# A mixture-of-experts kernel: one down product moved behind the last gate and up products, and output copies issued two at a time

## The diff under test

The down product of slot 132 (NS - 3), which stood in slot 133 between that slot's gate and up products and those of slot 134, now stands in slot 134 behind all gate and up products, ahead of the down product of slot 133. VectorE's scaling and adding of it (`total`) moves in the same way. The hardware loops over the last shared slots end one round of four slots earlier, as slots 131 to 134 have to be written out. The copies of the 21 early tiles go on two semaphores in turn, and each waits for the copy two before it.

```diff
-                count = (end - start - lead - 1) // per
+                count = (end - start - lead - 2) // per
                 loop(start + lead, count, per)
...
             pool.wait_ge(s_add, 16 * ET)
             for t in range(S1T):
-                pool.dma_start(out_rows[t], sum_tiles[t]).then_inc(s_oute, 16)
-            pool.wait_ge(s_oute, 16 * S1T)
+                if t >= 2:
+                    pool.wait_ge(s_oute[t % 2], 16 * (t // 2))
+                pool.dma_start(out_rows[t], sum_tiles[t]).then_inc(s_oute[t % 2], 16)
+            for b in range(2):
+                pool.wait_ge(s_oute[b], 16 * ((S1T + 1 - b) // 2))
...
# VectorE: the body under `if prev and prev.shared` is now total(prev), word for word
-                if prev and prev.shared:
+                if prev and prev.shared and prev.c != NS - 3:
+                    if prev.c == NS - 2:
+                        total(Slot(NS - 3))
+                    total(prev)
...
# TensorE: the body under `if prev` (L1332 to L1347) is now down(prev), word for word
-                if prev:
-                    e = expert_of(prev)
-                    pe.wait_ge(s_at, prev.n + 1)
...
+                if prev and prev.c != NS - 3:
+                    if prev.c == NS - 2:
+                        down(Slot(NS - 3))
+                    down(prev)
```

More of the change, by code:

```diff
@@ L250, in adaln_moe_kernel @@
         s_sum0, s_xr, s_accx = sems("s_sum0", "s_xr", "s_accx")
-        s_out, s_oute = sems("s_out0", "s_out1"), sem("s_oute")
+        s_out, s_oute = sems("s_out0", "s_out1"), sems("s_oute0", "s_oute1")
         s_pad0 = sem("s_pad0")
@@ L1105, in beside, with total @@
                     v.wait_ge(s_coef, 15)
+            def total(prev):
+                v.wait_ge(s_dn, prev.n + 1)
+                v.wait_ge(s_cy, prev.n + 1)
+                if prev.c == N2:
+                    v.wait_ge(s_pst[prev.tpar], 16 * (S1T // 2))
+                    V.tensor_scalar(acc[:, prev.tpar, :], p_y[prev.par], col(cy, prev.n), None, ALU.mult
+                                    ).then_inc(s_acc, 1)
+                else:
+                    if prev.half == 0:
+                        loads = prev.tq + 1 - (not prev.first and prev.tpar == S1T % 2)
+                        v.wait_ge(s_xin[prev.tpar], 16 * loads)
+                    else:
+                        v.wait_ge(s_acc, prev.k)
+                    V.scalar_tensor_tensor(out=acc[:, prev.tpar, :], in0=p_y[prev.par], scalar=col(cy, prev.n),
+                                           in1=acc[:, prev.tpar, :], op0=ALU.mult, op1=ALU.add).then_inc(s_acc, 1)
+                if prev.c == N2 + 2:
+                    v.wait_ge(s_xr, 16)
+                    v.wait_ge(s_acc, 2 * (S1T + 1))
+                    V.tensor_tensor(acc[:, S1T % 2, :], acc[:, S1T % 2, :], first_sum[:, :], ALU.add).then_inc(s_accx, 1)
             def slot(s, prev):
@@ L1300, in gate_up_low, with down @@
                 mm.then_inc(s_gu, 1)
+            def down(prev):
+                e = expert_of(prev)
+                pe.wait_ge(s_at, prev.n + 1)
+                if 2 <= prev.c < N1 + 2:
+                    pe.wait_ge(s_acc, prev.n - 1)
+                elif N1 + 2 <= prev.c < N2 + 2:
+                    pe.wait_ge(s_y, prev.n - 1 - N1)
+                elif prev.c >= N2 + 2:
+                    pe.wait_ge(s_acc, prev.n - 1 - ET)
+                parts = [(k, a_, b_) for k in range(KH) for a_, b_ in ((HI, HI), (HI, LO), (LO, HI))]
+                if prev.width == NARROW:
+                    parts = parts[:-3] + [(KH - 1, HI, HI), (KH - 1, LO, LO)]
+                for m, (k, a_, b_) in enumerate(parts):
+                    rows = HR if k == KH - 1 and not prev.shared else P
+                    mm = pe.matmul(p_y[prev.par], at[0:rows, prev.par, a_, k, :], weights(wd, prev, e, k, b_)[0:rows],
+                                   start=(m == 0), stop=(m == len(parts) - 1))
+                mm.then_inc(s_dn, 1)
             def slot(s, prev):
```

## The computation

```python
h      = x @ W.T + scaling * (x @ A[idx].T) @ B[idx].T
shared = silu(h @ Ws_gate) * (h @ Ws_up) @ Ws_down            # inner width 704
scores = softmax(h @ W_router);  the top 2 values -> combine[t, e]
y_e    = silu(h @ We_gate[e]) * (h @ We_up[e]) @ We_down[e]   # inner width 352, 8 experts
out    = x + shared + sum_e combine[t, e] * y_e
```

## Where the time went without the edit

| what | before |
|---|---|
| median of 3 runs | 1042.95 us (1042.66 to 1043.49) |
| profiled execution: its own time, span | 1047.41 us, 1045.6 us |
| TensorE busy | 1006.0 us (96%) |
| VectorE, ScalarE busy | 549.9 us, 552.5 us |
| mean granted clock of TensorE | 0.989 |
| copies out_dram<-sum_dram | 21, issued from 915.9 to 925.6 us; to landing 4.3 / 7.8 / 11.6 us (least, median, most) |
| stores out_dram<-acc | 11; to landing 2.0 / 2.0 / 9.0 us |
| DMA share, GB/s, 925.5 to 930.0 us | 0.99, 310 |
| DMA share, GB/s, 954.5 to 966.2 us | 0.19, 67 |
| granted clock 930.0 to 940.9 us, 940.9 to 946.0 us, 946.0 to 948.8 us | 1.00, 0.67, 1.00 |
| granted clock 1034.4 to 1039.3 us, 1039.3 to 1042.4 us | 1.00, 0.61 |

### One profiled run, no edit

How to read it: one execution, slowest core, us unless ns; L and a number is a source line. 1 busy time by engine, 2 the same in 40 slices (tenths; PEclk the granted TensorE clock), 3 DMA queues, 4 the chain that set the end, 5 groups by cost and what they waited for, 6 DMA issues and landing times.

```text
span 1045.6 us, 22579 instructions
## 1 busy us (share of the span) xinstructions
PE 1006.0 (96%) x7451; PEld 618.8 (59%) x7452; DVE 549.9 (53%) x1448; ACT 552.5 (53%) x779; POOL 315.2 (30%) x422
## 2 busy tenths in 40 slices
PE   4999999899999999999999999999999999989997
PEld 3566666455565566666666666666666666655554
DVE  6788887377676666563333333333333333454454
ACT  3777777443555554445555555555555555433332
POOL 1000002000787410024444444444444544230000
PEclk8999999999999999999999999999999999999998
DMA  6476677614254533125444444445444444482211
GB/s 177 157 235 232 222 230 238 216 47 159 49 150 130 125 119 108 52 63 84 85 81 80 81 87 83 80 80 85 85 81 80 82 88 71 70 283 69 72 60 41
DMA packets 67033, 120.69 MB, mean 115 GB/s; under 512 B 13608, under 2 KB 23992, under 8 KB 66456
## 3 DMA queue, kind: packets, MB, share of 16 engines
q0 software_dynamic: 19216, 46.31, 23.8%
q1 hardware_dynamic: 47768, 73.70, 22.3%
HBM read 75.93 MB, written 52.71 MB: 123 GB/s over the span
## 4 chain that ended last, share of the span: by engine, by line
PE 69%; DVE 15%; DMA 9%; ACT 4%; SPq 2%; issue 2%; POOL 0%; DVEq 0%; ACTq 0%
PE ps L1291 26%; PE ps L1345 21%; PE ps L1298 14%; DMA wu<-in_x_dram 5%; PE ps L1323 4%; PE ps L1179 3%; DVE wg L804 1%; DMA wd<-in_L_ffn_We_down_dram 1%; DVE small L765 1%; PE ps L1172 1%; DVE h L810 1%; DVE act L1112 1%; DVE wd L844 1%; ACT a L747 1%; DVE fsm L765 1%
## 5 line engine op out<-in xcount | busy, mean ns | idle before, releaser
L1291 PE MATMUL ps<-wg,ht 128*128 (+2 forms) x1080 | 325.2, 314 | 4.1 <-DMA ht<-ht_dram 4.1
L1291 PE MATMUL ps<-wu,ht 128*128 (+2 forms) x1080 | 325.1, 313 | 0.0
L1345 PE MATMUL ps<-wd,at 128*128 128x512 f16 (+2 forms) x1183 | 279.0, 380 | 5.3 <-ACT at L734 5.3
L1112 DVE SCALAR_TENSOR_TENSOR act<-ps,cu,act 128x352 f32<-128x352 f32 (+2 forms) x135 | 78.8, 584 | 354.5 <-ACT act L741 354.4
L1345 PEld LDWEIGHTS ps<-wd,at 128*128 128x128 f16 (+1 forms) x1183 | 112.9, 98 | 132.1 <-issue 10.5
L747 ACT ACTIVATE a<-act,fsm 128x352 f16<-128x352 f32 (+2 forms) x135 | 78.8, 584 | 181.6 <-DVE fsm L781 181.6
L734 ACT ACTIVATE at<-ps 128x768 f16<-128x768 f16 x135 | 109.4, 810 | 120.9 <-PE ps L1323 120.6
L1298 PE MATMUL ps<-wg,ht 128*128 (+2 forms) x540 | 163.0, 313 | 0.0
L1298 PE MATMUL ps<-wu,ht 128*128 (+2 forms) x540 | 163.0, 312 | 0.0
L1291 PEld LDWEIGHTS ps<-wg,ht 128*128 128x128 f16 x1080 | 105.9, 98 | 60.8 <-DMA ht<-ht_dram 4.6
L1291 PEld LDWEIGHTS ps<-wu,ht 128*128 128x128 f16 x1080 | 106.0, 98 | 56.0 <-issue 0.8
(11 more groups left out here) (198 smaller groups left out, 1080.0 us busy)
## 6 DMA issues: line engine op xcount, KB each, us to landing
wu<-in_x_dram SPq DMA_DIRECT2D x32, 256.0 KB, 4.4
h_dram<-h SPq DMA_DIRECT2D x32, 256.0 KB, 2.4
ht_dram<-hturn SPq DMA_DIRECT2D x32, 256.0 KB, 2.7
ht<-ht_dram SPq DMA_DIRECT2D x32, 256.0 KB, 3.3
acc<-in_x_dram SPq DMA_DIRECT2D x21, 256.0 KB, 2.8
sum_dram<-acc SPq DMA_DIRECT2D x21, 256.0 KB, 2.5
out_dram<-sum_dram POOLq DMA_DIRECT2D x21, 256.0 KB, 7.8
sum_dram<-in_x_dram POOLq DMA_DIRECT2D x12, 256.0 KB, 6.7
```

The lines of the kernel that those rows point to most:

```text
L1112: V.scalar_tensor_tensor(out=act[:, w_], in0=p_u[s.par][:, w_], scalar=col(cu, s.n), in1=act[:, w_], op0=ALU.mult, op1=ALU.mult).then_inc( ...
L1291: pe.matmul(dst[s.par][:, 0:s.width], ht[:, s.hpar, HI, k, :], weights(w, s, e, k, wh), start=(k == 0 and wh == HI), stop=False)
L1345: mm = pe.matmul(p_y[prev.par], at[0:rows, prev.par, a_, k, :], weights(wd, prev, e, k, b_)[0:rows], start=(m == 0), stop=(m == len(parts) ...
```

## Timing with the edit

New time over old: 0.9925, so faster.

| what | before | after |
|---|---|---|
| median of 5 runs, same chip | 1042.95 us (1042.40 to 1044.35) | 1035.89 us (1034.78 to 1038.15) |
| ratio, 95% interval | | 0.9925 [0.9906, 0.9945] |
| profiled execution: its own time, span | 1047.41 us, 1045.6 us | 1036.55 us, 1034.8 us |
| TensorE busy | 1006.0 us | 1001.3 us |
| mean granted clock | 0.989 | 0.995 |

The kernel is 0.75% faster [0.55%, 0.94%]. The medians differ by 7.1 us; the ratio, taken over 1042.95 us, puts the new time at 1035.1 us.

The account below looks back on a forecast made before the run. The prediction took TensorE, busy for 96% of the span, as the bound. It summed -5.9 (idle time and low clock near 937 us) + 0.3 (rest of it) - 0.2 (end) = -5.8 us, so 1037.2 us; range 1035.4 to 1040.2.

Parts of the forecast that it names:

- the term for the end of the kernel: From slot 133 on: TensorE idles about 1.7 us there, the moved product fills the 1.65 us gap; net -0.2 us.
- The loss of 0.3 us that was allowed for a rest of the hole: Near the first late store: of 5.9 us of idle time and low clock, 0.3 us was expected to stay.
- The hole is worth 5.9 us, and pacing closes it: Near 937 us: 4.07 us idle and 1.84 us low clock go, as the store lands in 3 to 4 us.
- The wait in SyncE's queue passes the burst on to TensorE: At the first late store, 9.00 us: sum load waits, rows' load behind it takes 3.33 us more, TensorE idles 4.07 us.
- Moving the down product doesn't bring the last gate and up products forward: Slot 133: taking out 1.73 us leaves TensorE idle about 1.7 us; filling the later 1.65 us gap is 0.1 us too much.
- a second low clock in slot 133's new idle time: Near the end: the new idle time may lower the clock earlier; no separate size, within the end's -0.2 us.

## Afterwards

### Why the prediction was right in its main part, and too small

The main cause of the gain is the pacing of the 21 copies. In the kernel before they went out in one burst that filled the DMA for some 20 us (share 0.99, 310 GB/s, between 925.5 and 930 us), and the first store of a late tile was issued behind them and took 9.00 us. SyncE's queue waited for that store before it issued the load of the sum, and the load of the transposed rows that TensorE wanted stood behind. TensorE idled for 4.07 us and then ran 16 matmuls at low clock, 1.84 us longer: together, the hole. The stretch around it, from the first gate matmul of slot 115 to that of slot 121, took 40.66 us before and 34.75 us after the change, 5.91 us less, and 34.75 us as well in a kernel with the 21 copies left out.

The step that failed is the term for the end of the kernel. It was put at -0.2 us and measured -1.24 us, of which 1.12 us is the clock of the last down product. The loss of 0.3 us that was allowed for a rest of the hole didn't come either.

Point by point:

- **The hole is worth 5.9 us, and pacing closes it.** Right in mechanism and size: the 4.07 us of idle time and the 1.84 us of low clock are the 5.91 us by which the two traces differ there. The prediction let the store land after 3 to 4 us and the rows just when TensorE wants them. In the full change the store took 2.4 us and the rows landed 1.7 us before the matmul that uses them (927.58 + 4.2 against 933.50). In the two kernels that were paced with the slots in their old order the store took 3.84 and 3.5 us, and the rows came 0.92 us late, which left 1.1 us of the hole, and in time. So a rest comes in some executions and not in others; whether the slot order matters to it isn't known.
- **The wait in SyncE's queue passes the burst on to TensorE.** This the prediction had, and it held. With the whole burst kept and only the rows' load moved ahead of the load of the sum, the stretch took 35.70 us, 5.0 us less. That doesn't split the 5.9 us into a share of the wait and a share of the burst: without the copies and with the old queue order the whole 5.91 us were gone as well. The hole needs both, the late store and the load that stands behind it, and taking away either removes most of it.
- **Moving the down product doesn't bring the last gate and up products forward.** Nearly right. TensorE idled for 1.49 us in slot 133, the last but one, where 1.7 us had been expected, and the last transposes began 13.15 us after the start of slot 133 instead of 13.28 us (1028.24 - 1015.09 and 1037.93 - 1024.65): 0.13 us earlier, not 0.1 us late.
- **The end at -0.2 us: this term was mis-sized.** From the first gate matmul of slot 133 on, the end took 19.71 us instead of 20.95 us. The last down product took 1.91 us at a granted clock of 1.00, instead of 3.03 us at 0.61, which is 1.12 of the 1.24 us. The prediction named this effect and then set it off against a second low clock in slot 133's new idle time. That did not come: the granted clock stayed at 1.00 through the 1.49 us of idle time there. At equal clock the new order is worth only 0.15 to 0.22 us (19.71 us, against 19.86 us without the copies and 19.87 and 19.93 us with the old order and useless matmuls in the gap).
- **What keeps the clock up at the end is probably the filled gap; eight single executions suggest it and don't prove it.** In the four kernels with 1.65 us of idle time ahead of the last transposes, the last down product took 3.03 us (the kernel before), 3.30 us (pacing alone), 3.42 us (the rows' load moved) and 1.91 us (no copies). In the four with that gap filled, by the moved product or by seven useless matmuls in the old order, it took 1.91 or 1.92 us each time. So the clock fell in three of four with the gap open and in none of four with it filled. The one at full clock with an open gap means that the gain of 1.1 us is not there in every execution, or needs something more: it is also the only one of the four in which TensorE had not waited for the rows some 95 us earlier. No run separates these two.
- **The sum.** Forecast -5.9 + 0.3 - 0.2 = -5.8 us; the two stretches of the traces give -5.91 - 1.24 = -7.15 us. The medians gave -7.1 us, to 1035.89 us, inside the range of 1035.4 to 1040.2 us; by the ratio, 0.9925, the time is 1035.1 us, just below it. The range was drawn too tightly on the fast side: the allowed loss of 0.3 us didn't come, and the end gave 1.0 us more than forecast.

Of TensorE's clock the trace shows two levels: matmuls of 384 columns took 0.33 us, and 0.53 us behind the hole where the granted clock was 0.51. The Trainium skill, in TensorE: Matmul & The Clock Gate, Part 1, says that the throttled state is the default and that activity releases it; by that rule, the trace agrees, with the low clock standing behind idle time in the hole and at the end, and nowhere in the slots between. Not all idle time had that effect: behind 0.77 and 0.92 us ahead of slot 119, in the kernels with the rows' load moved and with pacing alone, and behind 1.49 us in slot 133 after the change, the matmuls ran at full clock.

What stays open: by time, pacing alone gave 0.9958 [0.9932, 0.9984] and the slot order alone 0.9993 [0.9980, 1.0005]. Their product is 0.9951, while both together gave 0.9925 [0.9906, 0.9945]. The intervals overlap, and the executions of the kernel before scattered from 1040.4 to 1050.6 us in that comparison, so the times show neither a gain of the slot order by itself nor that the two parts help each other. That the end gained 1.24 us is read from the traces alone.

### What to carry to other kernels

A burst of bulk copies that nobody waits for can still set the time, if a short transfer on the critical path is issued behind it: look for the one transfer of a kind whose time to landing is far above its median (9.0 against 2.0 us here), and then for what stands behind it in its queue. Pacing the copies two at a time gave all of it back in two traces of three, and all but 1.1 us in the third. A queue order in which a load that is free to go doesn't stand behind a wait for a store gave 5.0 of the 5.9 us. When work is moved to fill TensorE's idle time, look at the clock of what comes after: filling the gap here was worth 0.15 to 0.22 us by itself and 1.1 us through the clock, in those executions in which the clock would have fallen.

### What the runs showed of the hardware that was not expected

A transfer issued behind the burst waited for it, although it came from another queue, and not only its landing was late: its data were. In the kernel before, the store went out at 928.23 us and landed at 937.2 us, when the copies had ended. The packets of the two DMA queues (software: GpSimd's copies; hardware: SyncE's store; number of packets, MB, share of 16 engines' time) from 928.2 to 932.2 us, and then from 932.2 to 937.3 us:

```profile
q0 software_dynamic: 154, 1.26, 101.4%
```

```profile
q0 software_dynamic: 128, 0.92, 50.2%
q1 hardware_dynamic: 144, 0.26, 13.5%
```

For 4 us the store of 256 KB moved no packet; after the change its first packets went 0.8 us after its issue. How long the wait is depends on what was issued ahead: a load of rows that went out at 916.5 us, 0.6 us after the first copy, landed after 5.8 us, long before the burst was over. With the rows' load moved, the store was issued at 922.20 us and the rows at 922.58 us, each 256 KB; neither moved a packet before 926 us, and they landed at 931.1 and 931.6 us, while the DMA share fell from 0.78 to 0.33 to 0.05 between 928 and 931.6 us.

The Trainium skill, in DMA: Bandwidth & Descriptors, Queues, rings and completion order, has each DMA engine take turns between the queues that have work; and it says of the semaphore increment that it is a strongly ordered write, which lands only after every earlier write from that DMA engine, across its queues. By the first sentence the store's packets would have gone between those of the copies from the start; in this trace they didn't for 4 us, and the measurement decides. The second sentence speaks of the increment and would let a landing be late; it doesn't account for packets that move late. Why the packets waited stays open.

Paced two at a time the 21 copies were issued from 912.6 to 950.2 us, 38 us instead of 10 us, each landing after 3.2 us instead of 7.8 us (medians), and the full change lost nothing by it between slots 115 and 121, 34.75 us against 34.75 us without any copies. The prediction had 45 us for the paced copies and 20 us for the burst; from first issue to last landing they took about 40 and 21 us.
